# Attention slots 0 to 2: the copy of the values moved from VectorE to ScalarE, and the projection matmuls dealt out by the exponential's planned end

### Which function is being tuned?

```python
x = x + attn(layernorm(x), wq, wk, wv, wo)
x = x + ffn(layernorm(x), w_gate, w_up, w_down)

# attn: 16 heads of 128, 4 key/value heads
q = rms_norm(rope(x @ wq)); k = rms_norm(rope(x @ wk)); v = x @ wv
scores = einsum('bqhd,bkhd->bhqk', q, k) / sqrt(128)
scores = where(causal, scores, -10000)
probs = softmax(scores)
y = einsum('bhqk,bkhd->bqhd', probs, v) @ wo
# ffn: hidden size 8192
silu(x @ w_gate.T) * (x @ w_up.T) @ w_down.T
```

### What does the change do?

Two things change. In slots 0 to 2 the item YC is done by ScalarE (an activation with Copy, counted on a new semaphore a_yc) instead of VectorE (tensor_copy, on v_yc); in slot 3 it stays on VectorE. And the number of filler matmuls between S and PV of a step is no longer the number left divided by the steps left: it is what the planner's clock says is needed to reach the end of the exponential that the next scores wait for (at most 10), with a floor that holds back about 9 matmuls for each head still to come in the window.

```diff
+YC_ACT = (0, 1, 2)
...
+    def need(self, n):
+
+        busy = self.t + 0.0
+        if n:
+            st = self.steps[n - 1]
+            busy += sum(x[3] for x in st.tiles) / 512.0 * MMT
+            if n - 1 == self.batches[st.batch][-1]:
+                busy += 3 * MMT
+        return max(0, int(round((self.ta_prev - busy) / MMT)))
...
         self.add("YC", hd)
-        self.dve(self.t, 0.7)
+        if hd // NH in YC_ACT:
+            self.act(self.t, 0.65)
+        else:
+            self.dve(self.t, 0.7)
...
                 quota = int(round(self.left() / float(stop - n)))
             else:
                 quota = self.left()
+            if window in range(NS) and n < stop:
+                spare = (stop - n) // (4 * (window + 1) - 1 if window else 3)
+                base = int(round(max(0, self.left() - 9 * spare) / float(stop - n)))
+                quota = max(base, min(self.need(n), 10))
             self.fill(min(quota, 24), n + 1 >= stop)
...
+        a_yc = sem("a_yc")
...
+        def values_copied(hd):
+            mine = hd // NH in YC_ACT
+            return a_yc if mine else v_yc, 1 + sum((i // NH in YC_ACT) == mine for i in range(hd))
...
                         if st.hd:
-                            e.wait_ge(v_yc, st.hd)
+                            e.wait_ge(*values_copied(st.hd - 1))
...
+                elif it[0] == "YC" and it[1] // NH in YC_ACT:
+                    hd = it[1]
+                    e.wait_ge(t_pv, max(s.n for s in steps if s.hd == hd) + 1)
+                    if hd > (1 if hd < NH else 0):
+                        e.wait_ge(v_ym, hd - 1 if hd < NH else hd)
+                    e.activation(values_at(hd)[:, :], bank(psY), AF.Copy).then_inc(a_yc, 1)
...
-                elif it[0] == "YC":
+                elif it[0] == "YC" and it[1] // NH not in YC_ACT:
...
-                    e.wait_ge(v_yc, hd + 1)
+                    e.wait_ge(*values_copied(hd))
```

### Where does the old version spend its time?

One profiled execution on the slowest core, in us unless ns is written; L12 is line 12 of the kernel. 1 busy time (PEld: TensorE's weight loads), 2 busy tenths in 40 slices (PEclk: granted clock), 3 DMA queues, 4 the chain that ended last, 5 costly groups with the idle time before them and its releaser, 6 DMA issues.

```text
span 3741.7 us, 56095 instructions; the slowest of 8 cores (3724.7 to 3741.7 us)
## 1 busy us (share of the span) xinstructions
PE 3632.8 (97%) x18039; PEld 1630.7 (44%) x18396; DVE 2238.7 (60%) x3002; ACT 1351.7 (36%) x1812; POOL 1185.9 (32%) x1222
## 2 busy tenths in 40 slices
PE   7899999999999999999999999999999999999999
PEld 3444344444443344444444444444444444444444
DVE  4677556453523637756755765866665665664664
ACT  3356456656688823213212212212211221221221
POOL 3133013111210013343343344344334334334334
PEclk9999999999999999999999999999999999999999
DMA  9135853651351176666566566579567557557557
GB/s 159 35 57 105 201 110 74 172 116 23 78 104 46 55 199 122 124 150 121 102 152 119 102 147 124 102 161 226 86 115 154 85 109 158 88 96 167 91 85 186
DMA packets 167256, 440.02 MB, mean 118 GB/s; under 512 B 15040, under 2 KB 35648, under 8 KB 166720
## 3 DMA queue, kind: packets, MB, share of 16 engines
q0 software_dynamic: 96032, 297.83, 46.3%
q1 hardware_dynamic: 70944, 138.57, 10.8%
HBM read 637.67 MB, written 71.30 MB: 189 GB/s over the span
## 4 chain that ended last, share of the span: by engine, by line
PE 88%; DVE 3%; issue 3%; DMA 2%; ACT 2%; POOL 1%; DVEq 0%; ACTq 0%; POOLq 0%; SPq 0%
PE ps L1891 60%; PE ps L1332 14%; PE ps L1379 5%; PE ps L1343 5%; PE ps L1392 2%; DMA xa<-xg 1%; ACT probs L1430 1%; DMA scr_o<-op 1%; PE ps L1361 0%; DMA raw<-wg 0%; POOL t1a L1738 0%; PE ps L1292 0%; DVE yc L1529 0%; PE ps L1419 0%; DMA op<-xo 0%
## 5 line engine op out<-in xcount | busy, mean ns | idle before, releaser
L1430 ACT ACTIVATE probs<-ps 128x1024 bf16<-128x1024 f32 (+1 forms) x576 | 542.9, 949 | 297.0 <-PE ps L1343 288.2
L1976 ACT ACTIVATE m<-ps 128x512 f32<-128x512 f32 x192 | 114.6, 597 | 1098.0 <-PE ps L1891 1098.0
L1891 PE MATMUL ps<-xa,scomb 128*128 128x512 bf16 x2011 | 481.0, 379 | 1.9
L1891 PE MATMUL ps<-xa,raw 128*128 128x512 bf16 x2001 | 479.4, 380 | 2.9 <-issue 0.6
L1891 PE MATMUL ps<-gt,raw 128*128 128x512 bf16 x2009 | 464.9, 381 | 7.8 <-DVE fr L2112 3.1
L1891 PE MATMUL ps<-xt,raw 128*128 128x512 bf16 x2010 | 461.5, 379 | 4.5 <-DVE gt L2084 2.5
L1853 POOL TENSOR_TENSOR m<-m,m 128x512 f32<-128x512 f32 x192 | 275.4, 1435 | 524.2 <-ACT m L1987 524.2
L1891 PE MATMUL ps<-gt,scomb 128*128 128x512 bf16 x1503 | 349.0, 379 | 1.8
L1379 PE MATMUL ps<-probs,vT 128*128 128x512 bf16 (+7 forms) x1249 | 317.2, 342 | 21.7 <-DVE yc L1529 14.1
L1343 PE MATMUL ps<-qy,kT 128*128 128x512 bf16 (+7 forms) x1235 | 314.9, 342 | 11.6 <-ACT probs L1430 6.6
L1891 PEld LDWEIGHTS ps<-gt,raw 128*128 128x128 bf16 x2048 | 201.0, 98 | 250.7 <-issue 11.7
(11 more groups left out here) (193 smaller groups left out, 4326.1 us busy)
## 6 DMA issues: line engine op xcount, KB each, us to landing
raw<-wg POOLq DMA_DIRECT2D x128, 512.0 KB, 7.5
raw<-wu POOLq DMA_DIRECT2D x128, 512.0 KB, 7.3
raw<-wd POOLq DMA_DIRECT2D x128, 512.0 KB, 8.6
fs<-scr_o SPq DMA_DIRECT2D x64, 512.0 KB, 11.4
ring<-wq POOLq DMA_DIRECT2D x48, 512.0 KB, 6.3
ring<-scr_wo POOLq DMA_DIRECT2D x48, 512.0 KB, 5.4
scr_o<-fs SPq DMA_DIRECT2D x48, 512.0 KB, 10.9
op<-xo SPq DMA_DIRECT2D x64, 256.0 KB, 7.3
```

Of the source, the lines that this page charges most:

```text
L1430: e.activation(probs[st.n % NPROB][:, 0:st.ncol], ps[:, (k % 2) * 1024:(k % 2) * 1024 + st.ncol], AF.Exp, scale=SCALE).then_inc(a_ex, 1)
L1891: mm = e.matmul(bank(x), weights(k, m, i), moving(kind, m, i), start=m in (1, 2, 3) and i == 0, stop=i == 7, skip_group_check=m > 3)
L1976: e.activation(m3[:, :], bank(x), AF.Copy).then_inc(a_sn, 1)
```

### How fast was the old version?

| | |
|---|---|
| time, median of 3 runs | 3741.24 us (3741.02 to 4309.12) |
| span of the profiled execution, slowest core (core 2) | 3741.7 us |
| spans of the 8 cores | 3724.7 to 3741.7 us |
| TensorE matmul busy | 3632.8 us (97%) |
| VectorE busy | 2238.7 us (60%) |
| ScalarE busy | 1351.7 us (36%) |
| GpSimd busy | 1185.9 us (32%) |
| chain that ended last, share of TensorE | 88% |

### Did it help?

Run time stayed within half a per cent, down by 0.46%.

| | before | after |
|---|---|---|
| time, median | 3741.4 us | 3727.1 us |
| span of the slowest core of the profiled execution | 3741.7 us | 3725.3 us |
| median of the spans of die 0 / die 1 | 3734.3 / 3733.4 us | 3718.7 / 3718.0 us |

The ratio is 0.9954, with a 95% interval of 0.9937 to 0.9971: by it the kernel became 17 us faster, between 11 and 24 us. The two medians differ by 14.3 us, and what follows is counted against that. It is a small gain, but clear of the noise. (In some executions a die ran at a lower clock, up to 4376 us; all times of this document leave them out.)

A forecast was written before the change was run, and what follows sets the result against it. The prediction took TensorE to bound the attention, with only its small waits winnable. Copy -9, hl -1.5, dealing -2 and ScalarE collisions +4 gave -8.5 us, from 3741.2 to about 3733 us, range 3722 to 3745 us.

The forecast's parts named there:

- TensorE bounds the attention, and only its small waits can be won: Attention: matmuls busy 192.2 of 200 and 145.2 of 150 us; waits in reach 23.3 us, 0.6% of the time.
- The copy is as long on either engine; the queue ahead of it differs; 9 us off its waits of 13.9: First PV of a head: copy 690 ns on VectorE, about 598 on ScalarE; shorter queue takes 9 us off 13.9.
- hl moves up with the copy gone, 1.5 us less: Selection matmul: hl, made by VectorE behind the copy, comes a copy earlier, taking 1.5 us off a 3.1 us wait.
- The dealing takes 2 us off the waits for the exponential: Scores in the attention: dealing filler matmuls by need takes 2 us off their 6.3 us wait for the exponential.
- Collisions on ScalarE cost 4 us: ScalarE in the attention, already busy 122.6 of 200 us in one stretch: new collisions from the copy add 4 us.
- the sum: Whole kernel: -9 - 1.5 - 2 + 4 = -8.5 us, so 3741.2 becomes about 3733 us.

### Why was the prediction right in its direction and range, and too small in its size?

The prediction said 3733 us, in 3722 to 3745: 8.5 us gained. The kernel after took 3727.1 us, 14.3 us less than the median before, and by the ratio (0.9954, 0.9937 to 0.9971) it gained 17 us. **The main cause of the gain is that the copy of the values no longer waits in VectorE's queue.** With that alone, and every engine's work in the same order as before, the kernel took 3728.8 against 3742.5 us: -14 us, and TensorE's wait for the copy was 3.8 instead of 16.3 us. Below, "hl" is the part of a head's softmax sums that VectorE makes at the end of the head and that one matmul of TensorE reads; waits are TensorE's over the attention, as means over the cores, where nothing else is said.

- *TensorE bounds the attention, and only its small waits can be won.* Right for most of it: waits fell by 9.2 us of the 14.1 us by which the attention became shorter. What it leaves out is the clock (below). The feed-forward stage did not change.
- *The copy is as long on either engine; the queue ahead of it differs; 9 us off its waits of 13.9.* Right: 597 ns on ScalarE against 692 ns on VectorE, and between 250 and 1250 us on the slowest core the wait went from 13.9 to 4.6 us, 9.3 less. Over the whole attention it is 11.0 less (16.3 to 5.3 us).
- *hl moves up with the copy gone, 1.5 us less.* Right for the engine, wrong for the change: with the copy moved and the old order kept, the wait for hl fell from 3.5 to 2.3 us, but in the kernel after it rose to 5.4. The planner takes hl to be ready earlier by the copy that it no longer charges to VectorE, and moves the matmul that reads hl forward by more than hl gains. With the copy still charged to VectorE in the plan, the whole change took 3721.4 instead of 3727.1 us, and the wait for hl was 2.9 us. So the change gives back 6 us by this alone. The prediction gave the planner's new charge no term; it is a change of the order on all engines.
- *The dealing takes 2 us off the waits for the exponential.* The size is about right (6.3 to 4.8 us), but it brings no time: the planned end of the exponential asks for more filler than the floor in 13 of 561 steps, and with the floor alone the kernel took 3724.9 us, no more than with both. The waits for the copy and for the reciprocal of the sums grow in exchange; the latter went from 0.2 to 2.8 us, and the prediction had no term for it. What the dealing wins it wins as a ramp, fewer matmuls early in a window and more late, and in slot 0: the waits of the queries' sums of squares for ScalarE's squares between 250 and 375 us, 5.0 us on the slowest core with the copy moved and the filler even, are 0.3 with the ramp in that window added. The prediction did not look at that wait at all.
- *Collisions on ScalarE cost 4 us.* Right for the copy by itself, wrong for the two parts together. With the copy moved and nothing else changed, the waits for ScalarE's squares and exponentials ahead of the first hl rose from 16.1 to 20.4 us, 4.3 us, and they ate up nearly all of the 4.8 us that the copy's own wait fell by there. The ramp takes that away: in the kernel after these waits are 14.0 us. This is the term of the sum that was mis-sized most.
- *What was missing: the clock.* The prediction had no term for it. Before, TensorE's granted clock fell to half for some microseconds at 410 to 425 us on 5 of 8 cores and at 435 to 450 us on 7 of 8, and after the change on none there; between the first and the last hl the lost clock went from 5.0 to 2.0 us. (The other 1.1 us of the difference lie ahead of the attention, where nothing was changed.) The second drop stood beside a wait of 2.42 us for the copy, and it is gone on every core as soon as the copy alone is moved, in the old order too: it is part of what the full queue cost. The first one stays with the copy alone (6 cores) and is gone with the dealing alone, which has other drops, beside waits of 2.2 to 2.6 us for the copy.

So the failed step is the sum: terms were sized one by one and added, the collisions were put in at +4 us, which the dealing removes, and the clock was left out. That the waits fell by about the predicted sum (9.2 against 8.5 us) is luck: the copy's term came out 2 us better and the collisions' about 6 us, hl's came out 3.4 us worse, and 2.6 us of waiting for the reciprocal were not in the sum. What lifts the gain above the forecast is mainly the clock, 3 us between the first and the last hl. How the two parts of the change work on each other:

| | copy on VectorE | copy on ScalarE, charged to ScalarE | copy on ScalarE, charged to VectorE |
|---|---|---|---|
| filler dealt evenly | 3742.5 us | 3736.1 us | 3728.8 us |
| filler dealt as a ramp | 3741.9 us | 3727.1 us | 3721.4 us |

(Each against the kernel before of its own session: 0, -6, -14 in the first row, -1, -14, -20 in the second.) The ramp is worth 1 us at most while the copy is on VectorE, which is within the noise, and 6 to 9 us once it isn't. With the ramp and the copy left on VectorE the waits for the copy grew from 16.3 to 19.7 us, and the lost clock up to the first hl from 7.6 to 10.8 us; together that is about what the ramp won elsewhere. That the ramp's fuller steps bring more rope work to VectorE just when a head ends, is the likely reason; it was not tested by itself.

What stays open: about 1 us of the gain that neither waits nor clock show, and which stops set off a drop of the clock. Most of those looked at stood beside a wait of over 2 us for a copy, but one core had the wait of 2.42 us without a drop, and the drop at 410 to 425 us had no stop longer than 1.72 us ahead of it.

### What carries over to other kernels?

Read a short copy that frees a bank by what stands ahead of it in its engine's queue, not by its length: 48 copies of 0.69 us off a full queue gave 14 us. Look at the new engine's queue too: ahead of the first hl its own work was late by as much as the copy came earlier. When a planner lays down the order, a cost that is changed in its model is a change of its own; run the new engine with the old charge before you believe the sum. And test two parts both singly and together: here one that is worth nothing alone was worth 6 to 9 us with the other.

### What did the runs show of the hardware that was not expected?

- A short stop for one copy can have a second loss beside it. In the kernel before, the first PV matmul of a head waited 2.42 us for its copy on all 8 cores, and around it the granted clock fell to the lower level on 7 of them, which cost 1.9 us of clock as a mean over the 8. With the copy on ScalarE both are gone.
- TensorE's clock also fell to half where no stop in the 10 us ahead of it was longer than 1.72 us (core 2, from 411 us); from 404 to 411 us the matmuls were busy 4.7 of the 7 us. The matmuls then started 0.43 us apart instead of 0.23 (starts at 411.96 and 412.39 us against 404.39 and 404.62 us).
- A stop costs more than the wait that the profile shows for it. A lone matmul of 512 columns is recorded with 0.38 us and seven in a row with 1.67 us (257.42 us, core 2 before), so one more costs 0.215 us, and a stream that is broken loses about 0.16 us beside the wait; this is an estimate from these two records, whose ends are modelled. With the copy moved and the old order kept, there are 36 stops between the first and the last hl instead of 48, worth about 2 us by this estimate.
